# One gated product of five blocks moved from VectorE to ScalarE and GpSimd

### What does this kernel compute?

```python
def _ffn(x, w1, w2, w3):
    return jax.nn.silu(x @ w1.T) * (x @ w3.T) @ w2.T
...
shared = jnp.zeros_like(xf)
for i in range(sw1.shape[0]):          # 2 shared experts, hidden width 256
    shared = shared + _ffn(xf, sw1[i], sw2[i], sw3[i])
logits = xf @ router_w.T + expert_bias
rw, sel = jax.lax.top_k(logits, TOPK)
```

### Which lines change?

The fourth product (n = 3) of blocks 0 to 4 leaves VectorE. ScalarE, after the fourth silu, copies the linear half out of its bank into `G[:, 3, :]` (`raise_chunk`), and GpSimd, after `query(i, 2)`, multiplies that by the silu in place (`last_product`). Two new semaphores carry it, `products(b, n)` counts the products that VectorE still makes ahead of chunk n of block b, and `down(b)` waits for both kinds. Blocks 5 to 7 keep the four products on VectorE.

```diff
--- before.py
+++ after.py
@@ -329,6 +329,8 @@
         s_f1 = sem("s_f1")
         s_silu = sem("s_silu")
         s_G = sem("s_G")
+        s_raised = sem("s_raised")
+        s_G_last = sem("s_G_last")
         s_f2 = sem("s_f2")
         s_shared = sem("s_shared")
         s_xsh = sem("s_xsh")
@@ -395,6 +397,10 @@
 
             return (G[:, n, :] if b < NB - 1 else (qT, decay)[n // NC][:, n % NC, :])
 
+        def products(b, n):
+
+            return NF1 * b + n - min(b, NB - 3) - (n == NF1 and b < NB - 3)
+
         def pair_of(b, n):
 
             return (abank, bbank) if b > NB - 3 and n % 2 == 0 else (ff[0], ff[1])
@@ -729,7 +735,9 @@
                     wait(pe, s_shared, min(b, NB - 2))
                 else:
                     wait(pe, s_hrow, NB - 1)
-                wait(pe, s_G, NF1 * b + n - (b > NB - 3))
+                wait(pe, s_G, products(b, n) - (b > NB - 3))
+                if n == 0 and b <= NB - 3:
+                    wait(pe, s_raised, b)
                 for j in range(2):
                     w = slice(j * HID + c * P, j * HID + (c + 1) * P)
                     ins = pe.matmul(pair_of(b, n)[j][:, :], w13[:, e, w], h2T(b), start=True, stop=True)
@@ -743,7 +751,8 @@
                     max_val=NEXP - 1, skip_runtime_bounds_check_because="the table holds minima with NEXP - 1")[1]
 
             def down(b):
-                wait(pe, s_G, NF1 * (b + 1))
+                wait(pe, s_G, products(b, NF1))
+                wait(pe, s_G_last, min(b + 1, NB - 3))
                 if b == 0:
                     pe.wait_ge(s_w2g, B)
                 for t in range(NT):
@@ -1037,9 +1046,16 @@
                 ins.then_inc(s_hrow, 1)
 
             def silu_chunk(b, n):
-                wait(act, s_G, NF1 * b + n - 1)
+                wait(act, s_G, products(b, n - 1) if n else products(b, 0) - (b > NB - 3))
+                if n == 1:
+                    wait(act, s_G_last, min(b, NB - 3))
                 wait(act, s_f1, NF1 * b + n + 1)
                 act.activation(silu[:, n % NC, :], pair_of(b, n)[0][:, :], ACT.Silu).then_inc(s_silu, 1)
+
+            def raise_chunk(b):
+                wait(act, s_f2, b)
+                wait(act, s_f1, NF1 * (b + 1))
+                act.activation(hidden(b, NF1 - 1), pair_of(b, NF1 - 1)[1][:, :], ACT.Copy).then_inc(s_raised, 1)
 
             def weigh(b):
                 wait(act, s_dif, b + 1)
@@ -1100,6 +1116,8 @@
                 if i == 1:
                     split_w13(NSH + 1, NSH + 2)
                 on(silu_chunk, i - 3, 3)
+                if i < NB:
+                    on(raise_chunk, i - 3)
                 on(square_mean, i - 1)
                 on(take_v, i + 1)
                 on(take_decay, i + 1)
@@ -1210,6 +1228,11 @@
                 x_b = xall[:, b * NT:(b + 1) * NT, :]
                 pool.tensor_tensor(x_b, x_b, shared[:, :, :], ALU.add).then_inc(s_xsh, 1)
 
+            def last_product(b):
+                wait(pool, s_raised, b + 1)
+                wait(pool, s_silu, NF1 * (b + 1))
+                pool.tensor_tensor(hidden(b, NF1 - 1), hidden(b, NF1 - 1), silu[:, (NF1 - 1) % NC, :], ALU.mult).then_inc(s_G_last, 1)
+
             def number_rows(b):
 
                 wait(pool, s_hrow, b + 1)
@@ -1312,6 +1335,7 @@
                     split_w13(NSH + 6, NSH + 7)
                 on(scatter, i - 3, 2, 3)
                 on(query, i, 2)
+                on(last_product, i - 3)
                 if i == 1:
                     split_w13(NSH + 2, NSH + 3)
                 on(scatter, i - 3, 3, 4)
@@ -1659,7 +1683,6 @@
                 on(update, i, 2)
                 on(scan, i, 2)
                 on(update, i, 3)
-                on(product, i - 3, 3)
                 on(scan, i, 3)
                 if i == 1:
                     raw_statistics(7 * NT, NB * NT)
```

### What does the profiler show before the change?

One profiled execution on the slowest core, in us unless ns is written; L12 is line 12 of the kernel. 1 busy time (PEld: TensorE's weight loads), 2 busy tenths in 40 slices (PEclk: granted clock), 3 DMA queues, 4 the chain that ended last, 5 costly groups with the idle time before them and its releaser, 6 DMA issues. The chain is left out here.

```text
span 421.5 us, 8185 instructions
## 1 busy us (share of the span) xinstructions
PE 374.8 (89%) x2078; PEld 253.6 (60%) x2078; DVE 317.6 (75%) x931; ACT 186.3 (44%) x480; POOL 257.7 (61%) x351
## 2 busy tenths in 40 slices
PE   8989997689989999899797789879998998999785
PEld 5434532454745637456383365558887887888385
DVE  5899899969998989999999573726665665666545
ACT  2353445426554554435322415225554554555710
POOL 1243545746866848758585767636886886788400
PEclk9999979869999999999988899999999999999999
DMA  8574845523444332534340011313332332231395
GB/s 246 121 179 104 256 121 157 152 67 77 105 101 114 92 91 76 127 88 107 82 101 26 22 43 38 89 46 89 95 94 68 96 93 79 78 95 57 98 354 179
DMA packets 37022, 45.33 MB, mean 108 GB/s; under 512 B 5482, under 2 KB 22770, under 8 KB 36834
## 3 DMA queue, kind: packets, MB, share of 16 engines
q1 hardware_dynamic: 32658, 35.92, 32.4%
q0 software_dynamic: 4320, 8.89, 6.5%
HBM read 17.03 MB, written 12.03 MB: 69 GB/s over the span
## 5 line engine op out<-in xcount | busy, mean ns | idle before, releaser
L1206 POOL TENSOR_TENSOR qS<-S,qT 128x512 f32<-128x512 f32 x56 | 71.1, 1272 | 47.4 <-DVE S L1501 25.1
L1375 POOL DMA_INDIRECT y_dram<-S x71 | 70.7, 996 | 18.2 <-issue 16.3
L1228 POOL DMA_INDIRECT h_dram<-h,target_i x56 | 56.1, 1002 | 15.4 <-issue 15.4
L1744 DVE COPY qS<-ff 128x256 f32<-128x256 f32 x71 | 30.2, 425 | 41.3 <-PE ff L887 41.3
L590 PE MATMUL ff<-hT,watt 128*128 128x512 f32 x76 | 43.6, 660 | 3.1 <-ACT decay L960 2.2
L1488 DVE TENSOR_TENSOR at<-vs,obank 128x512 f32<-128x512 f32 x64 | 43.6, 682 | 0.3
L1170 ACT ACTIVATE S<-ff 128x256 f32<-128x256 f32 x71 | 27.2, 383 | 34.4 <-PE ff L880 34.4
L1042 ACT ACTIVATE work<-ff 128x512 f32<-128x512 f32 x32 | 19.0, 593 | 50.4 <-PE ff L735 50.4
L1501 DVE TENSOR_TENSOR_SCAN S<-decay,S,at 128x512 f32<-128x512 f32 x32 | 40.7, 1273 | 0.5
L1501 DVE TENSOR_TENSOR_SCAN S<-decay,at 128x512 f32<-128x512 f32 x32 | 38.7, 1213 | 0.6
L878 PE MATMUL ff<-w_hi,vs 128*128 x71 | 34.2, 482 | 3.2 <-issue 3.2
(11 more groups left out here) (251 smaller groups left out, 829.3 us busy)
## 6 DMA issues: line engine op xcount, KB each, us to landing
vs<-vT SPq DMA_DIRECT2D x64, 256.0 KB, 3.0
S<-h_dram SPq DMA_DIRECT2D x71, 64.5 KB, 1.8
xall<-in_x SPq DMA_DIRECT2D x8, 256.0 KB, 5.6
work<-in_w13T SPq DMA_DIRECT2D x8, 256.0 KB, 3.2
w_hi<-y_dram SPq DMA_DIRECT2D x8, 256.0 KB, 5.4
w_lo<-y_dram SPq DMA_DIRECT2D x8, 256.0 KB, 7.1
out<-xall SPq DMA_DIRECT2D x8, 256.0 KB, 2.8
w_sb<-in_w2T SPq DMA_DIRECT2D x1, 1280.0 KB, 7.2
```

Of the source, the lines that this page charges most:

```text
L1206: pool.tensor_tensor(qS[:, v, :], S[:, v, :], qT[:, b % 2, :], ALU.mult).then_inc(s_qS, 1)
L1228: pool.indirect_dma_start(out=h_dram[:, :], out_offset=bass.IndirectOffsetOnAxis(ap=target_i[:, b % 2, k, t:t + 1], axis=0), in_=token_row ...
L1375: pool.indirect_dma_start(out=y_dram[:, :], out_offset=bass.IndirectOffsetOnAxis(ap=rows[:, u, P:P + 1].bitcast(I32), axis=0), in_=y_sb[:, ...
L1744: dve.tensor_copy(t_GT[:, u % RING, :], ff[2 + u % 2][:, 0:HID]).then_inc(s_tGT, 1)
```

### How long did it take before?

| what | value |
|---|---|
| time, median of 3 runs | 424.84 us |
| the profiled execution: its time | 423.56 us |
| its span | 421.5 us |
| PE (TensorE) busy | 374.8 us (89%) |
| DVE (VectorE) busy | 317.6 us (75%) |
| POOL (GpSimd) busy | 257.7 us (61%) |
| ACT (ScalarE) busy | 186.3 us (44%) |
| L1613, the gated products of VectorE | 28 in blocks 0 to 6, 691 ns each |
| L1206, the query products of GpSimd | 56, 1272 ns each |

### Faster or slower?

Change in run time: +2.2%.

The changed kernel takes 434.77 us (median of 4 runs, 433.97 to 435.47), beside 424.74 us for the kernel before on the same chip. The ratio is 1.022, 95% interval 1.0179 to 1.026: the change costs about 10 us.

A forecast was written before the change was run, and what follows sets the result against it. VectorE sets the pace, tied at the routing maxima with the chain through transposes and logits. Delays of 5.6 us in four periods and 3.2 us for block 4 sum to 8.8 us, a little perhaps absorbed: 433.0 us, range 427.5 to 438.0.

The forecast's parts named there:

- 8.8 us of delay on the path: Path that sets the kernel's end: 5.6 us from four periods plus 3.2 us for block 4.
- the chain to the logits: Before the routing maxima: statistics, normalised rows, transposes and logits were said to tie with VectorE's own work.
- nothing in the rest of a period gives the delay back: After the late maxima: VectorE has no idle there, so none of the delay is recovered.
- the down projection would start 1.7 us later: TensorE, waiting for GpSimd's product: start moves from 163.57 to 165.3, logits by 1.3 us; 1.4 us taken for each of four periods.
- the sum: Delay over the moved products: 5.6 us for four periods and 3.2 us for block 4, 8.8 us in all.
- in the last of the five: Block 4's projection: takes 5.47 us at a lower clock, starts about 3.5 us later, costs about 3.2 us.
- the drain: The forecast said it may absorb a little of the 8.8 us delay; no separate size was given.
- the offset would move by 0.8 us: GpSimd's offset, after product and scatter: moves 0.8 us to 165.80, which the down projection covers.
- 0.68 us of each product: VectorE's list: one 0.68 us product fewer per period, 3.4 us in five.
- the copy on ScalarE finds room: ScalarE's added copy takes about 0.6 us, as its silu does, and was expected to fit.
- The strongest way to the other side: Delayed projection overlaps waits taken as fixed, VectorE is not held at the maxima, only its 3.4 us count: 421.4 us.

### Why was the prediction right?

The change makes the kernel 10 us slower (434.77 beside 424.74 us), and the prediction said 433.0 us, by 8.8 us of delay on the path less a little. The main cause of the outcome is the place of the fourth product in GpSimd's list, behind a query product and ahead of a scatter and the small offset: from there it holds back the routing logits in two ways. It makes the down projection on TensorE wait (1.8 us in the first of the five periods that hold a moved product, 8.5 us in the other four), behind which transposes and logits stand, and it pushes GpSimd's small offset for the second norm, which the rows of the same transposes need. With both taken away, and the copy and the product still made, the kernel took 423.4 us, 1.8 us less than the kernel before beside it; in that kernel the projection read the third product in place of the fourth, so that it had nothing to wait for, and GpSimd made the product behind the offset.

Point by point. In what follows, the stretch is the time from the maxima of period 2 to those of period 7, which holds the five moved products.

- That VectorE and the chain to the logits tie at the routing maxima, so that any delay of the chain shows in full: right. VectorE's wait there went from none to 11.6 us in five periods.
- That nothing in the rest of a period gives the delay back, because VectorE has no idle there: right in its outcome, wrong in its reason. VectorE waited 0.88 us for the third silu in each of periods 4 to 6 of the kernel before; the wait was 0.88 us in the changed kernel too, so it took up nothing.
- That the down projection would start 1.7 us later and the logits 1.3 to 1.4 us later in four periods: right. TensorE waited 1.6 to 1.8 us, and the periods grew by 1.65, 1.37, 1.17 and 1.38 us, 5.6 us together, as in the sum.
- That in the last of the five the projection would start about 3.5 us later, take its 5.47 us at a lower clock, and so cost about 3.2 us: right in kind, 0.5 us too small. It started 3.6 us later and cost 3.69 us: the idle time before the projection was 3.75 us, and the projection took 6.11 us at a granted clock of 0.60, where it had taken 5.47 us at 0.68.
- That the drain might absorb a little: wrong. The part behind the stretch got 0.4 us longer. Of the 1.8 us between 433.0 and 434.77 us, about 1 us is this step and 0.5 us the last projection. The traced execution lost another 2.2 us before the first moved product, of which the prediction says nothing; how much of it is in the median is open, so that the forecast came this near is in part luck.
- That the offset would move by 0.8 us and that the down projection would cover it: the offset moved by 0.6 to 1.1 us, and the cover is right for the changed kernel, where the transposes start with no idle behind the projection. But it lay only 0.7 us behind (rows ready at 173.46, transposes at 174.16). With the wait of the projection taken out and the push left, the stretch was still 5.1 us longer than before; 4.1 of the 9.3 us were gone.
- That 0.68 us of each product, 3.4 us in all, come off VectorE: mis-sized. The gain did not count in the changed kernel, since VectorE waits at the maxima. Where it does count, with both ways of delay cut, the stretch became 1.8 us shorter; at the place of the product 0.42 to 0.49 us were saved, as the next instruction had started 0.60 us after it and a gap of 0.1 us opens without it, and in period 3 most of that was lost again in a wait of 0.31 us for the logits.
- That the copy on ScalarE finds room: right for the changed kernel. With the copy alone, and the product on VectorE, the kernel took 428.4 us beside 425.2 us. Its trace was 1.9 us longer in the stretch, nearly all of it at the product, which there waits for the copy; 1.9 us longer in the period behind the stretch, where matmuls behind the logits ran at a granted clock of 0.53 and took 3.60 instead of 1.96 us; and 2.2 us longer before the first moved product.
- The strongest way to the other side, only VectorE's shorter list counts, 421.4 us: it would have needed both the wait and the push to vanish, and when they did the kernel took 423.4 us, 1.8 us less than before and not 3.4.

The Trainium skill, page "GPSIMD Engine Reference", section "4.1 Engine selection", says that GpSimd is about twice as slow as VectorE in elementwise operations with two inputs and has no port to PSUM. The trace agrees on the first: the product takes 1.28 us on GpSimd, 0.69 us on VectorE. The second is why the change needs ScalarE's copy. Neither costs 10 us by itself, as the kernel that took 423.4 us still has both. By an estimate from these durations, a product as short as VectorE's would have ended 0.6 us sooner, of the 1.6 to 1.8 us that TensorE waited.

### What carries over to other kernels?

Before work is moved to an engine with a low busy share, find the place that it gets in that engine's list, who waits for the result, and what stands behind it in both lists. GpSimd was busy 61% of the span and had 4.2 to 5.1 us free in one piece in periods 4 to 7, but not between the query product and the offset, where the product was put; the cost, 10 us, was three times the 3.4 us of VectorE time that were moved.

What an instruction costs a busy engine is the distance between the starts of its neighbours with and without it (0.49 us in period 5), not the length of its row (0.68 us). And where two chains end within 0.7 us of each other, cutting the one gives back only about that difference (0.6 us here).

### What did the runs show of the hardware?

A wait in front of TensorE can cost twice. With 1.6 to 1.8 us of idle time before it the down projection kept the full clock and took 3.8 us; with 3.0 to 5.2 us it took 5.2 to 6.5 us, at a granted clock of 0.56 to 0.72 over the stretch. That made the kernel in which GpSimd made the product behind the offset take 447.3 us instead of the 441 us expected. What else decides is open: in period 7 of the kernel before the projection had no idle time directly before it and took 5.47 us at 0.68, and in the kernel with both ways of delay cut, also without idle before it, 3.74 us at 1.00. The Trainium skill, page "TensorE: Matmul & The Clock Gate", section "Part 1: The HAM clock gate (the "warmup" mystery)", gives this clock 1.2 GHz in the idle state and 2.4 GHz in the busy one. The trace agrees with two such levels, as 128x512 matmul pairs of one form (L590) took 1.02 us at a granted clock of 1.00, and 1.9 to 2.1 us where it had fallen.

The 2.2 us by which the profiled execution of the changed kernel is behind already at the maxima of period 2 go with this clock too. Stretches of 5 us, before and then after; each row gives the busy time of every engine, and the column PEclk is the granted clock:

```profile
core 0: us, PE busy (x) PEld busy (x) DVE busy (x) ACT busy (x) POOL busy (x), PEclk, DMA share, GB/s
55.00:60.00 5.00, 5.00 (x9) 1.98 (x9) 4.26 (x18) 1.93 (x5) 2.56 (x3) 0.68 0.37 108
60.00:65.00 5.00, 4.42 (x11) 1.68 (x9) 4.89 (x13) 1.85 (x5) 2.46 (x2) 1.00 0.53 138
65.00:70.00 5.00, 2.47 (x11) 1.41 (x12) 4.82 (x11) 2.35 (x6) 3.71 (x3) 1.00 0.61 139
70.00:75.00 5.00, 5.00 (x31) 1.86 (x30) 4.55 (x6) 3.15 (x7) 3.06 (x4) 1.00 0.47 145
```

```profile
55.00:60.00 5.00, 5.00 (x13) 2.19 (x12) 4.51 (x17) 2.38 (x6) 3.04 (x3) 1.00 0.36 108
60.00:65.00 5.00, 4.13 (x13) 1.55 (x11) 4.89 (x15) 2.54 (x6) 3.03 (x3) 1.00 0.59 157
65.00:70.00 5.00, 1.46 (x5) 1.09 (x6) 4.86 (x7) 1.20 (x3) 2.66 (x3) 0.75 0.63 157
70.00:75.00 5.00, 5.00 (x16) 0.88 (x19) 2.96 (x4) 2.85 (x6) 1.27 (x2) 0.57 0.39 109
```

No moved product lies here. The kernel fills a hole of TensorE with matmuls of no use. In the traced execution of the kernel before they ran partly at the low clock, took 7.02 us, left 1.38 us of idle time, and the clock held through the next matmuls. In that of the changed kernel they ran at the high clock, took 6.17 us, left 2.68 us of idle time, and the clock fell. At the transposes behind that idle time the changed kernel is still 0.5 us ahead (67.67 beside 68.16 us); at the maxima it is 2.2 us behind. The kernel with both ways of delay cut, whose time is 1.8 us below that of the kernel before, shows the second pattern as well (6.17 and 2.66 us), and so do the other three (6.17 and 2.69 to 2.79 us). The second pattern thus stands in all five traces with the change and the first in the only trace without it. Whether the change brings it about or chance does stays open, and so how much of the 2.2 us is in the medians; those differ by 10.0 us, the profiled executions by 11.6.
